# A MetaFormer block with a chunked scan: x laid out twice by the host, tokens ordered by step and chunk, powers in pairs, one stream of scan steps

### Which function is being tuned?

```python
x = x + conv(ln_c(x))          # conv(v) = block(v) + block(v with its two image axes exchanged), exchanged back;
                               # the block works token by token, so both terms are equal
# block, for each token t:
t = ln(t) * g0 + b0
y1 = ln(t) * g1 + b1
t = t + (sigmoid(y1) * y1) @ W_out.T
y2 = ln(t) * g2 + b2
w = y2 @ W_whiten.T
t = t + sigmoid(w @ W_recep.T) * (square(relu(w @ W_key.T)) @ W_value.T)
# the second half, x = x' with tokens in rows of a batch:
Wx = batch_norm(ln(x') @ W.T) * gamma + beta        # statistics over all 65536 tokens
y[k] = sigmoid(Wx[k] + y[k-1] @ V.T)                # a scan along the 16384 tokens of each batch
out = x' + y
```

### What was edited?

- The host lays x out twice, once by channels and once by tokens, both in the order step, batch, chunk. The transpose of x at the start of a tile goes away; VectorE and ScalarE read the tokens' copy from SBUF. The output comes back in the same order and the host sorts it. The weights come transposed from the host.
- Chunks have 64 tokens instead of 16, so one step over all four batches has 4 groups of 256 columns; the scan is one stream of 12 + 64 steps. wx and xp come in a ring of 16 steps, 7 of which lie outside the first stage's memory; the last 12 steps of wx have their own place.
- The powers are taken two at a time over 8 columns: the first norm of one tile with the second norm of the tile ahead, the third with the last of the tile four ahead.
- The low half of y2 is computed on VectorE instead of GpSimd. wx is stored in plain order.
- The scan's argument is written back into PSUM, and ScalarE reads it there. All of xp + y is added on GpSimd (before, VectorE took three of four tiles of the last batch).

```diff
...
+L = 64
...
-    L = 16
...
+    NC = B * CH
...
+    G = B
+    PAIR_A, PAIR_B = 1, 4
+    AHEAD = 7
+    SLOTS = 16
...
+        def slot(s):
+            k = s % SLOTS
+            return ahead[:, k * 2 * NC:(k + 1) * 2 * NC] if k < AHEAD else arena[:, (k - AHEAD) * 2 * NC:(k - AHEAD + 1) * 2 * NC]
+
+        def wx_step(s):
+            return tail[:, (s - L + WARM) * NC:(s - L + WARM + 1) * NC] if s >= L - WARM else slot(s)[:, 0:NC]
+
+        def xp_step(s):
+            return slot(s)[:, NC:2 * NC]
+
+        def group(ap, g):
+            return ap[:, g * CH:(g + 1) * CH]
...
+                if live(base, n0):
+                    wait(sp, xn_ok, base + n0 - 1)
+                    sp.dma_start(x_tok[n0 % 2], x_t[:, bass.ds((base + n0) * N, N)]).then_inc(x_tok_in[n0 % 2], 16)
...
+                if live(base, n4, PAIR_B):
+                    wait(sp, turned, base + n4 + 1)
                     for g in range(BLK):
-                        sp.dma_start(token_quarter(rs2_rows, base + n4, g), rs2_turn[SQ * g:SQ * g + BLK, :])\
-                          .then_inc(rs2_out[n4 % 2], 16)
+                        sp.dma_start(token_quarter(base + n4, g), rs_turn[SQ * g:SQ * g + 2 * BLK, :]).then_inc(rows_out[n4 % 2], 16)
...
+                    wait(sp, rows_out[n4 % 2], ring(base, n4, 2, 16 * BLK))
+                    sp.dma_start(rs_bc[n4 % 2], token_rows(base + n4)).then_inc(rows_in[n4 % 2], 16)
...
+            for s in range(AHEAD, SLOTS):
+                load_wx(s)
+                load_xp(s)
+            for s in range(L):
+                sp.wait_ge(added, TPS * (s + 1))
+                sp.dma_start(columns(out, s), xp_step(s)).then_inc(out_done[s % SLOTS], 16)
+                if s + SLOTS < L - WARM:
+                    for g in range(G):
+                        sp.wait_ge(z_mm[g], WARM + s + 1)
+                    load_wx(s + SLOTS)
+                e = s - 2
+                if e >= 0 and e + SLOTS < L:
+                    sp.wait_ge(out_done[e % SLOTS], 16 * (e // SLOTS + 1))
+                    load_xp(e + SLOTS)
...
-                    wait(pe, xn_ok, base + n0)
-                    turn(p_x, x_in[n0 % 4]).then_inc(x_tr, 1)
...
+            for w in range(1, WARM):
                 for g in range(G):
-                    pe.wait_ge(y_ok[g], done + WARM)
-                    v_y(g, first_y[b % 2][:, g * GC:(g + 1) * GC])
-                with pe.Fori(1, L) as s:
-                    for g in range(G):
-                        pe.wait_ge(y_ok[g], s + done + WARM)
-                        v_y(g, group_of(wx_buf[b % 2], g, s - 1))
-
-            for g in range(G):
-                pe.wait_ge(y_ok[g], B * (WARM + L))
-            for i, t in enumerate(DVE_TILES):
-                if i >= 4:
-                    pe.wait_ge(last_dve, i - 3)
-                pe.matmul(banks[4 + i % 4][:, :], ident[:, :], last_tile(last_y, t), start=True, stop=True).then_inc(y_up, 1)
-
-            pe.wait_ge(agreed, B + 1)
-            pe.transpose(banks[2][0:1, 0:C], agree_all[:, :], ident[:, :]).then_inc(flag_mm, 1)
+                    pe.wait_ge(y_ok[g], w)
+                    v_y(g, warm_y[g])
+            for s in range(L):
+                for g in range(G):
+                    pe.wait_ge(y_ok[g], WARM + s)
+                    v_y(g, group(wx_step(s - 1), g) if s else first_y[g])
...
+                if live(base, n9):
+                    wait(dve, wx_mm, base + n9 + 1)
+                    wait(dve, rows_in[(n9 + PAIR_B) % 2], ring(base, n9 + PAIR_B, 2))
+                    wait(dve, wx_stored[n9 % 2], ring(base, n9 - 2, 2))
+                    wait(dve, bn_ok, base + n9 - 1)
+                    dve.tensor_tensor(wx[n9 % 2], p_wx[:, :], rs_bc[(n9 + PAIR_B) % 2][:, N:2 * N], ALU.mult).then_inc(wx_ok, 1)
...
+                    wait(dve, y2_hi_ok, base + n5 + 1)
+                    wait(dve, hid_mm[3], base + n5)
+                    dve.tensor_tensor(y2_lo[:, :], y2, y2_hi[:, :].bitcast(f32), ALU.subtract).then_inc(y2_lo_ok, 1)
...
+                    sums("0", x_tok[n0 % 2])
...
-                    dve.tensor_tensor(wx[n10 % 2].rearrange("p (s c) -> p c s", c=CPT), by_chunk(p_wx[:, :]),
-                                      by_chunk(rse_bc[n10 % 2]), ALU.mult).then_inc(wx_ok, 1)
...
-                    sums("0", p_x)
...
+            def argument(g, wx_cols, count):
+                dve.wait_ge(z_mm[g], count)
+                dve.scalar_tensor_tensor(out=banks[g][:, 0:CH], in0=group(wx_cols, g), scalar=bn_scale[:, 0:1],
+                                         in1=banks[g][:, 0:CH], op0=ALU.mult, op1=ALU.add).then_inc(pre_ok[g], 1)
+
+            dve.wait_ge(bn_ready, 1)
+            for w in range(1, WARM):
+                dve.wait_ge(tail_in[w], 16)
                 for g in range(G):
-                    argument(g, 0, done + WARM)
-                with dve.Fori(1, L) as s:
-                    for g in range(G):
-                        argument(g, s, s + done + WARM)
-                if b:
-                    all_agree(b - 1)
-
-            dve.wait_ge(last_xp_in, 16 * STAGES)
-            for i, t in enumerate(DVE_TILES):
-                dve.wait_ge(y_up, i + 1)
-                at = last_tile(last_xp, t).rearrange("p (c s) -> p c s", s=L)
-                dve.tensor_tensor(at, steps_as_tokens(banks[4 + i % 4][:, :]), at, ALU.add).then_inc(last_dve, 1)
-                if i == 2 * len(DVE_TILES) // 3:
-                    all_agree(B - 1)
-            dve.wait_ge(agreed, B)
-            dve.tensor_reduce(agree_all[:, :], agree[:, :], AX.X, ALU.min).then_inc(agreed, 1)
+                    argument(g, wx_step(L - WARM + w), w)
+            for s in range(L):
+                if s < L - WARM:
+                    dve.wait_ge(wx_in[s % SLOTS], 16 * (s // SLOTS + 1))
+                for g in range(G):
+                    argument(g, wx_step(s), WARM + s)
...
-                        s_ = act.activation(xn[:, j * C:(j + 1) * C], p_x[:, j * C:(j + 1) * C], ACT.Identity,
-                                            bias=shift0[:, j:j + 1], scale=rs["0"][:, j:j + 1])
+                        s_ = act.activation(xn[:, j * C:(j + 1) * C], x_tok[n0 % 2][:, j * C:(j + 1) * C], ACT.Identity,
+                                            bias=shift0[:, j:j + 1], scale=rs_a[n0 % 2][:, j:j + 1])
...
+                act.activation(dst, banks[g][:, 0:CH], ACT.Sigmoid, bias=bn_bias[:, 0:1]).then_inc(y_ok[g], 1)
...
+                    state(g, warm_y[g], w)
...
+                    state(g, group(wx_step(s), g), WARM + s)
...
-                pool.tensor_tensor(rs[k][:, 0:BLK], veps[k][:, :], neg_half[:, :], ALU.pow).then_inc(rs_ok[k], 1)
...
-                    pool.tensor_tensor(y2_lo[:, :], y2, y2_hi[:, :].bitcast(f32), ALU.subtract).then_inc(y2_lo_ok, 1)
...
+                if live(base, n0, PAIR_A):
+                    wait(pool, aggr_ok["0"], upto(base, n0 + 1))
+                    wait(pool, aggr_ok["1"], base + n0 - PAIR_A + 1)
+                    wait(pool, rs_a_ok, base + n0)
+                    pool.tensor_tensor(veps_a[:, :], variances(mv_a), eps_a[:, :], ALU.add).then_inc(var_a, 1)
+                    wait(pool, var_a, base + n0 + 1)
+                    wait(pool, xn_ok, base + n0 - 1)
+                    wait(pool, u_ok, base + n0 - 1 - PAIR_A)
+                    pool.tensor_tensor(rs_a[n0 % 2][:, :], veps_a[:, :], neg_half[:, :], ALU.pow).then_inc(rs_a_ok, 1)
...
+                if live(base, n0):
+                    wait(pool, xn_ok, base + n0 + 1)
+                    wait(pool, t0_ok, base + n0)
+                    pool.tensor_tensor(xg, xn, g0_row, ALU.mult).then_inc(xg_ok, 1)
+                    wait(pool, xg_ok, base + n0 + 1)
+                    wait(pool, t1_ok, base + n0 - 1)
+                    pool.tensor_tensor(t0[n0 % 2], xg, b0_row, ALU.add).then_inc(t0_ok, 1)
+                if live(base, n2, PAIR_B):
+                    wait(pool, aggr_ok["2"], upto(base, n2 + 1))
+                    wait(pool, aggr_ok["e"], base + n2 - PAIR_B + 1)
+                    wait(pool, rs_b_ok, base + n2)
+                    pool.tensor_tensor(veps_b[:, :], variances(mv_b), eps_b[:, :], ALU.add).then_inc(var_b, 1)
+                    wait(pool, var_b, base + n2 + 1)
+                    wait(pool, turned, base + n2)
+                    pool.tensor_tensor(rs_b[:, 0:2 * BLK], veps_b[:, :], neg_half[:, :], ALU.pow).then_inc(rs_b_ok, 1)
...
+            for s in range(L):
+                pool.wait_ge(xp_in[s % SLOTS], 16 * (s // SLOTS + 1))
+                for t in range(TPS):
+                    for g in range(t * G // TPS, (t + 1) * G // TPS):
+                        pool.wait_ge(y_ok[g], WARM + s + 1)
+                    half = xp_step(s)[:, t * N:(t + 1) * N]
+                    pool.tensor_tensor(half, half, wx_step(s)[:, t * N:(t + 1) * N], ALU.add).then_inc(added, 1)
...
+    x_c = x.reshape(B, C, CH, L).transpose(1, 3, 0, 2).reshape(C, -1)
```

(169 more changed lines are left out.)

739 lines of the change are left out of this document (251 added, 488 removed).

### Where does the old version spend its time?

One profiled execution on the slowest core, in us unless ns is written; L12 is line 12 of the kernel. 1 busy time (PEld: TensorE's weight loads), 2 busy tenths in 40 slices (PEclk: granted clock), 3 DMA queues, 4 the chain that ended last, 5 costly groups with the idle time before them and its releaser, 6 DMA issues.

```text
span 1709.8 us, 40196 instructions
## 1 busy us (share of the span) xinstructions
PE 1606.2 (94%) x7217; PEld 1084.6 (63%) x7217; DVE 1469.3 (86%) x5860; ACT 1409.0 (82%) x2883; POOL 1417.6 (83%) x1676
## 2 busy tenths in 40 slices
PE   2599999999999999999999998999999995999997
PEld 2466666666666666666666665666666663665563
DVE  1579999999999999999999997999999965888886
ACT  0499989998899998899989996899989972888882
POOL 1689999999999999999999997999999951565996
PEclk9899999999999999999999999999999997999999
DMA  2124443434443444454444454444444335279997
GB/s 57 35 74 128 131 125 126 123 123 130 129 123 125 127 130 126 145 154 148 153 153 149 149 191 148 125 125 123 127 128 126 120 114 193 123 292 405 415 417 300
DMA packets 131497, 270.82 MB, mean 158 GB/s; under 512 B 22529, under 2 KB 24705, under 8 KB 131329
## 3 DMA queue, kind: packets, MB, share of 16 engines
q1 hardware_dynamic: 130592, 270.41, 47.4%
q10 hardware_dynamic: 864, 0.00, 0.0%
HBM read 169.15 MB, written 101.19 MB: 158 GB/s over the span
## 4 chain that ended last, share of the span: by engine, by line
PE 88%; POOL 4%; issue 3%; DMA 2%; DVE 1%; SPq 1%; ACT 1%; DVEq 0%; POOLq 0%; ACTq 0%
PE bank L444 25%; PE bank L420 13%; PE bank L522 9%; PE bank L425 9%; PE bank L426 9%; PE bank L427 9%; PE bank L432 7%; PE bank L450 6%; POOL arena L987 3%; PE bank L545 1%; DMA wx_even<-x_prime 1%; DMA arena<-in_x 1%; SPq L337 0%; POOL arena L912 0%; POOL arena L920 0%
## 5 line engine op out<-in xcount | busy, mean ns | idle before, releaser
L444 PE MATMUL bank<-arena,value_T 128*128 128x512 f32 x1024 | 481.1, 592 | 0.0
L885 POOL TENSOR_TENSOR rs<-veps,neg_half 128x4 f32<-128x4 f32 x384 | 390.7, 1018 | 0.3
L420 PEld LDWEIGHTS bank<-ident,arena 128*128 128x128 f32 x2048 | 259.1, 143 | 159.3 <-issue 92.7
L420 PE MATMUL bank<-ident,arena 128*128 128x128 f32 x2048 | 314.0, 277 | 37.5 <-ACT arena L811 15.9
L822 ACT ACTIVATE arena<-arena,shift,rs 128x128 f32<-128x128 f32 x512 | 211.2, 484 | 107.4 <-DVE shift L594 107.3
L444 PEld LDWEIGHTS bank<-arena,value_T 128*128 128x128 f32 x1024 | 193.3, 189 | 146.3 <-issue 123.5
L425 PE MATMUL bank<-y_hi,key_lo 128*128 128x512 f32 x512 | 284.8, 556 | 0.9 <-ACT arena L817 0.7
L567 DVE BATCH_NORM_STATS2 st<-arena 128x6 f32<-128x128 f32 x1024 | 215.4, 272 | 18.0 <-POOL arena L920 18.0
L811 ACT ACTIVATE arena<-bank,shift,rs 128x128 f32<-128x128 f32 x512 | 193.0, 458 | 21.5 <-DVE shift L658 19.1
L928 POOL TENSOR_TENSOR y_lo<-arena,y_hi 128x512 fp32r<-128x512 f32 x128 | 163.7, 1279 | 47.8 <-ACT y_hi L774 47.8
L427 PE MATMUL bank<-y_hi,key_hi 128*128 128x512 f32 x512 | 202.6, 396 | 0.0
(11 more groups left out here) (121 smaller groups left out, 3455.6 us busy)
## 6 DMA issues: line engine op xcount, KB each, us to landing
arena<-in_x SPq DMA_DIRECT2D x128, 256.0 KB, 2.8
arena<-rs_rows SPq DMA_DIRECT2D x128, 256.0 KB, 3.2
x_prime<-arena SPq DMA_DIRECT2D x128, 256.0 KB, 2.0
arena<-rse_rows SPq DMA_DIRECT2D x128, 256.0 KB, 3.8
w_x<-arena SPq DMA_DIRECT2D x128, 256.0 KB, 2.2
arena<-x_prime SPq DMA_DIRECT2D x48, 512.0 KB, 10.2
out<-arena SPq DMA_DIRECT2D x48, 512.0 KB, 9.9
rs_rows<-rs_turn SPq DMA_DIRECT2D x512, 0.5 KB
```

The lines of the kernel that those rows point to most:

```text
L420: mm = pe.transpose(bank[:, j * C:(j + 1) * C], tile[:, j * C:(j + 1) * C], ident[:, :])
L444: return pe.matmul(p_kv[:, :], value_T[:, j * C:(j + 1) * C], hid[j], start=(j == 0), stop=(j == HB - 1))
L885: pool.tensor_tensor(rs[k][:, 0:BLK], veps[k][:, :], neg_half[:, :], ALU.pow).then_inc(rs_ok[k], 1)
```

### How long did it take before?

| what | value |
|---|---|
| median of three runs | 1712.25 us |
| the profiled execution's own time | 1711.63 us |
| span of its trace | 1709.8 us |
| busy share of the span: TensorE, VectorE, ScalarE, GpSimd | 94%, 86%, 82%, 83% |
| first multiplication of the scan in the chain of waits, from the span's start | 1444.50 us |
| one step of the scan, four groups, by the distance of its entries in the chain of waits | 2.11 us |
| GpSimd power of 128x1, 128x4 elements | 549 ns, 1018 ns |
| VectorE tile-wide add or multiply with one operand in PSUM (128x512) | 673 to 692 ns |
| VectorE multiply that stores wx in another order (128x512) | 1071 ns |
| VectorE shift of 128x4, first and second norm | 159 ns, 1008 ns |
| ScalarE normalization of 128x128, from PSUM, from SBUF | 458 ns, 484 ns |
| transfer rate in the last slices of the span | 405, 415, 417, 300 GB/s |

### What did the forecast say?

The prediction took TensorE to set the tiles' floor, expecting 10.2 us a tile, and transfers to set the end: the scan begins near 1410 us, plus 212 us for 87 MB, gives 1622 us, range 1575 to 1675.

### Did it help?

New time over old: 0.9285, so faster.

The kernel after takes 1589.22 us, the median of four runs (1587.91 to 1590.49), beside 1711.25 us for the kernel before, the median of four (1709.33 to 1714.26): a ratio of 0.9285, with a 95% interval of 0.9269 to 0.9302. It is 122 us faster; the forecast was 1622 us, with a range of 1575 to 1675.

The account below looks back on a forecast made before the run.

Parts of the forecast that it names:

- three savings: Whole kernel: 26 us over 128 tiles, 8 us at the start, 54 us in the scan and output stage.
- the start: Before the tiles run steadily: some 8 us less, so with the tiles' saving the scan begins near 1410 instead of 1444 us.
- the tile's floor: Tiles before the scan: TensorE loses four of 16 transposes, worth 0.43 us, so its floor becomes about 10.0 us.
- the last stage: From the scan's beginning to the end: transfers of 87 MB at 386 to 417 GB/s set the end, about 212 us.
- 13% share of the transposes in the chain: Tiles before the scan: transposes hold 13% of the span in TensorE's chain of waits, 222 us for 16 a tile.
- I expect 10.2 us a tile: Tiles before the scan: 10.2 us each against about 10.4 us before, 26 us less over 128 tiles.
- a line through 549 and 1018 ns: GpSimd's powers: from one and four elements, eight estimated at 1.64 us; two pairs save 0.8 us a tile.
- its strongest rival: Tiles: one pair of powers ties two tiles into a circle; at 11.2 us a tile, end near 1750 us; slower overall 0.04.
- the 410 GB/s of the forecast: Scan and output stage: the transfer rate for 87 MB in 212 us, given as 386 to 417 GB/s.

### Why was the prediction right on the whole, and where it was wrong?

The forecast was 1622 us, from three savings: 26 us in the tiles, 8 us at the start and 54 us in the stage of the scan and the output. It came out at 1589.22 us from 1711.25, inside the range of 1575 to 1675, with savings of 49, 29.5 and 43 us. The largest is that of the tiles: TensorE sets their pace, and it lost four of 16 transposes, which gave 0.44 of the 0.47 us that a tile gained. The direction and the mechanisms of the tile's floor and of the last stage hold; the tile, the start and the last stage were each mis-sized. In part it was luck that the time came so near: the tiles and the start gave 45 us more than forecast, and the last stage 11 us less.

**The tile: the floor was right, the distance kept from it was not.** The main cause of the gain in the tiles is the turn of x that left TensorE. In the middle of both kernels the chain of waits holds TensorE's work alone, in pieces of the same length (four transposes 0.44 us, for one), with one group of four transposes fewer after; with four transposes a tile given back to it, the kernel took 1641.55 us, 52 us more, and the tile 10.39 instead of 9.95 us. The floor of "about 10.0 us" from a 13% share of the transposes in the chain was therefore good. The step that failed is "I expect 10.2 us a tile": it let VectorE's small shift and the low halves collide with GpSimd. They hardly did: the low half took 676 ns on VectorE, as little as an add with one operand in PSUM, since it falls into the 1.86 us of a tile in which GpSimd waits for ScalarE; the second norm's shift fell from 1008 to 150 ns while the first norm's rose from 159 to 480 ns; and the tile reached 9.95 us. The 127 tiles at 10.42 - 9.95 us would give 60 us; part of what is missing to 49 us is a halt of TensorE of 11.7 us behind the early loads of the scan, where the kernel before lost 6.7 us; the rest was not traced.

**GpSimd's relief: one half of it was needed, the other not.** The forecast put a power of eight columns at 1.64 us by a line through 549 and 1018 ns; it took 1.64 us. It treated the saving as room on an engine that isn't the bound. The low halves were just that: put back on GpSimd alone, they left the kernel at 1590.15 us. The pairs were not: with each power split into two of four columns the kernel took 1621.6 us and the tile 10.21 us, although GpSimd was then busy for only 317 of 400 us. The forecast had named the way, as its strongest rival: a circle that ties one tile to the next through the paired powers. Its terms come to 8.3 us and some hand-overs, with one pair of powers, the statistics, and a shift of up to 1.0 us. In the trace the circle runs through both pairs, as GpSimd takes them one behind the other, and its shift waits for the add of xp: VectorE's shift of 128x4 elements, 150 ns where it runs alone, ends only when GpSimd's add ends (1.17 us in the slow case). With the powers split the circle took 10.21 us on the mean, as long as the tile; with pairs it is shorter by twice 0.37 us, an estimated 9.5 us, and stays below TensorE's 9.95. TensorE's busy time doesn't tell the two kernels apart, as it reads 399.98 of 400 us with the powers split, where its weight loads wait 0.28 us a tile. So the turn's 0.44 us could be won in full only because the powers shrank along with it: with them split, 0.21 us of a tile's 10.42 us were won.

The Trainium skill, page "SBUF — State Buffer", section "SBUF: two separate sides", states that a VectorE operation with two SBUF inputs and a GpSimd operation that reads SBUF contend for one port pair by an exclusive lock, held for the whole instruction by whichever starts first. By that rule the shift, whose inputs both lie in SBUF, stands until the add is over. The traces agree: the ends of shift and add lie at 614.76 and 614.74 us with the powers split, and at 618.97 and 618.96 us in the kernel after.

**The start: 8 us forecast, 29.5 us measured.** The step named no row for it. The first norm's first multiplication on GpSimd moved from 40.2 to 21.9 us. In both kernels this norm stands behind the preparation of the weights. Before, it lasted until TensorE's first turn of x at 32.94 us, and the statistics and the power followed. After, the weights come transposed and VectorE ends their preparation at 20.1 us; statistics and power of the first norm are done by 10.44 us, and its shift starts at 20.01 us. The way from there to the first xp shrank from 60.2 to 49.0 us. This is read from the two traces; no run took the parts apart.

**The last stage: right pace, 10 us too short.** Before, the scan set the pace: its multiplications fill the chain of waits up to some 1616 us, one step every 2.11 us for most of its 112 steps, and the adds of the output follow. After, 76 steps of that length would take 160 us, but the stage takes 222.4 us, against 212 us forecast from 87 MB. The bytes were right: 391 GB/s over 222 us. That transfers pace it is shown twice. With 16.8 MB of stores left out the kernel took 1556.45 us, 33 us less. With an estimated 32 us more work for TensorE in the steps it took 1595.68 us, only 6.5 us more. The missing 10 us lie mostly near the beginning: the rate is 309 GB/s from 1366 to 1395 us and 407 GB/s from there to 1550 us. The transfers start near their top rate, 409 to 413 GB/s from 1371 to 1386 us; by then the ring of steps is almost full while the scan warms up, and the first output is added at 1391.6 us only. From 1386 to 1406 us the rate is 224 GB/s, which costs an estimated 9 us against the 410 GB/s of the forecast (87 MB in 212 us). The sum had taken that rate for the whole stage.

The Trainium skill, page "DMA: Bandwidth & Descriptors", section "Where 436 GB/s comes from", puts the ceiling of the SBUF side at 435 GB/s. The 407 GB/s from 1395 to 1550 us, and the 418 GB/s from 1420 to 1500 us within them, lie just under it. The same section states that for transfers between HBM and SBUF the HBM side binds, at about 358 GB/s. The rate measured for this kernel on one core lies above that, and the measurement decides.

Whether longer chunks alone would have given the 43 us was not tried; the step count is argued from the two traces.

### What carries over to other kernels?

When one engine is full and the others nearly so, taking work from it pays its full price only if no circle from one tile to the next lies close behind; add up such a circle by the timeline, with what stands in its way on the engines that it passes, and don't trust an engine's busy sum. Relief for an engine off the path is worth nothing unless it shortens that circle: of two reliefs of GpSimd one, of 0.74 us of work a tile, was worth 32 us, and the other, of 1.28 us, nothing. Where steps are made cheaper, count the bytes that the stage must move, and add the time in which the buffers are full and nothing is ready to be stored.

### What did the runs show of the hardware that wasn't expected?

- VectorE's operation on 128x4 elements took from 150 ns to 1.17 us, and its end followed that of GpSimd's tile-wide add next to it.
- With half of the stores, GpSimd adds without pause, and VectorE's four comparisons of 128x256 at the end took 16.21 us, one of them 15.19 us and the others some 0.41 us; in the kernel after the four took 4.84 us.
- GpSimd's power took 549, 1007 to 1018 and 1635 to 1647 ns for one, four and eight columns: about 0.39 us and then 0.16 us a column.
- A row transfer of the norm took 10.84 us behind fourteen loads of 512 KB, and 2.95 us without them. These are two places in one run; no run left the loads out.
- TensorE's busy time read 400 us of 400 us where its tile took 9.95 us, and 399.98 us where its tile took 10.21 us and its weight loads waited.
